# VectorE makes the low part of the hidden activations (hL) before the gate's index and the statistics of two tiles

### Which function is being tuned?

```python
edge_index = jnp.stack([src, dst])
x = x + gnn(_layernorm(x), edge_index, W, b)
    # norm = dis[row] * dis[col];  h = x @ W.T + b
    # relu(segment_sum(norm[:, None] * h[row], col))
x = x + ffn(_layernorm(x)[None], Wg, bg, W1, b1, W2, b2, Ws1, bs1, Ws2, bs2)[0]
    # weights, selected = top_k(x @ Wg + bg, 2); weights = softmax(weights)
    # h = relu(x @ W1[e] + b1[e]);  y = h @ W2[e] + b2[e]
    # out = sum over the two selected experts of weight * y
    #     + 0.5 * (relu(x @ Ws1 + bs1) @ Ws2 + bs2)
```

### What does the change do?

VectorE's low3 (hL of tile s-5) moves from behind the gate's one-hots to directly behind low1 (aL) and the mean and variance of the edges' rows, ahead of the gate's index, the statistics of x of tile s+2, the statistics of x1 and the one-hots. Every other instruction and wait is kept.

```diff
@@ -1405,6 +1405,8 @@
                     add_sums(s.back(-1))
                 if prepared:
                     edge_mean_var(prepared)
+                if s.back(S_T3).exists():
+                    low3(s.back(S_T3))
                 if g.exists():
                     gate_index(g)
                 if s.back(-2).exists():
@@ -1414,8 +1416,6 @@
                     stats_x1(s.back(S_STATS))
                 if g.exists():
                     gate_same(g)
-                if s.back(S_T3).exists():
-                    low3(s.back(S_T3))
                 if s.back(-2).exists():
                     mean_var(0, s.back(-2))
                 if s.back(S_STATS).exists():
```

### What did one profiled run look like?

The page is one execution under the profiler, slowest core; times in us unless marked ns, Lnnn a source line. Parts: engine busy times, 40 slices in busy tenths (PEclk is TensorE's granted clock), DMA queues, the critical chain, the costliest instruction groups (busy, mean ns, idle before and its releaser), DMA issues.

```text
span 692.3 us, 14693 instructions
## 1 busy us (share of the span) xinstructions
PE 644.9 (93%) x3677; PEld 543.5 (79%) x3677; DVE 527.6 (76%) x1657; ACT 353.3 (51%) x723; POOL 431.2 (62%) x1138
## 2 busy tenths in 40 slices
PE   2866899999999999999999999999999999999985
PEld 2645787888888888887888888888888888888874
DVE  7987787877777777777777776777777777777754
ACT  1336565555655655655445444544454445454531
POOL 5456777777777777777755555555555555555551
PEclk9978999999999999999999999999999999999999
DMA  7430545444444544445433332233223322331101
GB/s 184 117 107 16 159 128 174 153 137 137 137 137 156 163 154 151 139 151 161 142 92 92 112 116 91 92 120 106 91 91 116 112 91 95 118 106 47 47 30 50
DMA packets 45867, 79.94 MB, mean 115 GB/s; under 512 B 11190, under 2 KB 11319, under 8 KB 45842
## 3 DMA queue, kind: packets, MB, share of 16 engines
q1 hardware_dynamic: 44082, 73.90, 33.4%
q0 software_dynamic: 1760, 5.77, 3.3%
HBM read 48.34 MB, written 31.31 MB: 115 GB/s over the span
## 4 chain that ended last, share of the span: by engine, by line
PE 86%; DVE 6%; issue 3%; POOL 2%; ACT 2%; DMA 0%; SPq 0%; ACTq 0%; POOLq 0%; DVEq 0%
PE bank L974 70%; PE bank L968 5%; PE bank L999 5%; PE bank L959 2%; PE bank L1016 2%; DVE both L1152 1%; PE bank L1017 1%; DVE both L1167 1%; DVE st L1194 1%; DVE hot_own L1234 1%; POOL rstd L558 0%; DMA cst<-constants_dram 0%; DVE both L1367 0%; PE bank L955 0%; PE bank L931 0%
## 5 line engine op out<-in xcount | busy, mean ns | idle before, releaser
L974 PE MATMUL bank<-wH,split 128*128 128x512 f32 x632 | 212.2, 397 | 0.0
L974 PE MATMUL bank<-w1H,split 128*128 128x296 f32 x632 | 143.1, 300 | 1.1 <-DVE split L1316 1.1
L974 PEld LDWEIGHTS bank<-wH,split 128*128 128x128 f32 x632 | 119.5, 189 | 25.4
L974 PE MATMUL bank<-wL,split 128*128 128x512 f32 x316 | 125.2, 396 | 0.0
L807 ACT ACTIVATE w_nat<-both,shift,scale 128x512 f32<-128x512 f32 x79 | 64.4, 816 | 96.2 <-POOL shift L568 96.1
L800 ACT ACTIVATE both<-bank,dis 128x512 f32<-128x512 f32 x79 | 54.4, 688 | 113.1 <-PE bank L974 113.1
L974 PEld LDWEIGHTS bank<-w1H,split 128*128 128x128 f32 x632 | 107.4, 189 | 5.1 <-issue 1.5
L1331 DVE COPY lg<-bank 128x8 f32<-128x8 f32 x79 | 13.1, 166 | 123.1 <-PE bank L974 122.9
L618 POOL TENSOR_TENSOR both<-both,xr 128x512 f32<-128x512 f32 x79 | 102.0, 1291 | 1.4
L974 PE MATMUL bank<-w1L,split 128*128 128x296 f32 x316 | 88.7, 300 | 0.0
L610 POOL TENSOR_TENSOR pick<-same,gw 128x16 f32<-128x16 f32 x79 | 17.0, 216 | 106.4 <-DVE same L1345 104.9
(11 more groups left out here) (192 smaller groups left out, 1425.8 us busy)
## 6 DMA issues: line engine op xcount, KB each, us to landing
xr<-in_x_dram SPq DMA_DIRECT2D x78, 256.0 KB, 2.8
out_dram<-both SPq DMA_DIRECT2D x78, 256.0 KB, 2.1
win<-edge_rows SPq DMA_DIRECT2D x73, 258.0 KB, 2.8
edge_rows<-staged SPq DMA_DIRECT2D x18, 516.0 KB, 2.7
w_nat<-in_L_gnn_W_dram SPq DMA_DIRECT2D x1, 1024.0 KB, 6.7
edge_rows<-first_rows SPq DMA_DIRECT2D x2, 512.0 KB, 4.7
w_nat<-in_L_ffn_W_dram SPq DMA_DIRECT2D x4, 128.0 KB
w_nat<-in_L_ffn_W_dram SPq DMA_DIRECT2D x1, 512.0 KB
```

What stands on the lines that cost most here:

```text
L974: last = mm(out, l, r, start=(i == 0), stop=(i == len(groups) - 1))
```

### How long did it take before?

| | |
|---|---|
| time, median of 3 runs | 692.61 us (692.6 to 694.55) |
| the profiled execution: its own time, its span | 694.11 us, 692.3 us |
| TensorE busy | 644.9 us, 93% |
| VectorE busy | 527.6 us, 76% |
| ScalarE busy | 353.3 us, 51% |
| GpSimd busy | 431.2 us, 62% |
| share of the chain of waits that ended last | TensorE 86%, VectorE 6%, issue 3%, GpSimd 2%, ScalarE 2% |
| granted clock of TensorE, 140 to 620 us | 1.00 of full speed |
| from one T1 to the next, tile without staging | 401.31 to 409.00: 7.69 us |
| the same, even staging tile | 236.26 to 244.04: 7.78 us |
| z1 of that tile done, its transposes (T2) | 243.59, 244.81 |
| gate weights (g3v) done, VectorE's use of them begins | 405.82, 406.43 |

### What did the forecast say?

TensorE was taken to bound the kernel, pausing at F2 for hL. 11.1 us (79 tiles) plus 7.7 us (15 odd staging tiles) gave 18.8 us, or 673.8 us; some 4 us taken back gave 677.5 us, range 673 to 684.

### Faster or slower?

The kernel now needs 2.6% less time.

The changed kernel takes 674.97 us (median of 4 runs, 674.23 to 675.55) where the kernel before takes 692.61 us (692.52 to 694.55): a ratio of 0.974, 95% interval 0.972 to 0.976, or 17.6 us less. The profiled executions differ by more, 692.3 to 673.0 us of span, because the profiled run of before was itself 1.5 us over its median (694.11 us).

The account below looks back on a forecast made before the run.

Parts of the forecast that it names:

- The main cause: At the start of F2, TensorE waits for hL; moved forward, hL is done 1.4 us before F2 wants it.
- The size in a tile without staging: F2's start in tiles without edge preparation: late hL costs 0.14 us a tile; over 79 tiles, 11.1 us.
- The size in the staging tiles: F2's start in odd tiles with edge preparation: pause 0.51 us longer, 15 tiles, 7.7 us; 0.79 us a pair.
- The payback: Staging tiles: one-hots and GpSimd's gate weights, norms and z1 come 0.42 us later, using up slack; some 4 us taken back.
- The start and the drain: First and last tiles: no term of their own, counted at 0.14 us a tile like all others.
- The forecast of slower: GpSimd's chain turns critical in 30 staging tiles, 0.42 us each, hL's gain lost there: 699.5 us; chance of slower 0.03.

### Why was the prediction right, and where its sizes were off?

**The main cause held.** The forecast said that TensorE bounds the kernel, that the second FFN product (F2) waits in every tile for hL (the low part of the hidden activations, which VectorE makes), and that hL in front ends that wait: 677.5 us, measured 674.97. The kernel became faster because this wait is gone, and runs show it from three sides. With VectorE's order left alone and only TensorE's wait for hL moved to the first product that reads it (the late wait in what follows), the kernel took 667.6 us and each tile without preparation of the edges' rows (staging) 7.50 us, the same as with hL in front (7.68 before). With hL moved only half of the way the tile was also at 7.50 us, so it is a threshold: what arrives before the first weights are loaded is early enough. With hL 0.14 us later than before, a tile paid 0.12 us and the kernel took 701.9 us.

**The size in a tile without staging: 0.14 us forecast, 0.18 measured.** The forecast took a late start of 0.07 us and another 0.07 us to the next start from one tile. Over the 40 tiles without staging that makes 5.6 us, and 7.0 were measured. Five of them stood at the loop's turn, where VectorE reached hL later, and took 0.1 us more before: 0.5 of the missing 1.4 us; with 1.5 us of slack that no longer counts. The rest, 0.02 us a tile, is spread over F2 and F1.

**The size in the staging tiles: a pair of them was forecast to lose 0.79 us of waits; it was 0.95.** That is what a pair gained (15.97 to 15.02 us) with the late wait on TensorE and nothing else changed. The step that mis-sized it took the row's idle time of 0.51 us for the delay. But a matmul is shown with 0.40 us while the next starts 0.23 us behind it, so an idle time hides 0.17 us of delay. In an odd tile of the kernel before, the last four products with W are

```profile
231.30 1.10 PE L974 MATMUL bank<-wH,split 128*128 128x512 f32 x4
```

and start 0.23 us apart, the last at 232.00; F2 started at 232.91, so there were 0.91 us where 0.23 were due, 0.68 us of delay. That accounts for 0.10 of the missing 0.16 us; the rest is of the kind seen in the other tiles.

**The payback: 4 us forecast, 5.2 us measured, and by the way that was named.** The forecast had the gate's one-hots (masks that VectorE makes, and that GpSimd turns into the gate's weights) come 0.42 us later, GpSimd's gate weights and norms with them, and the slack used up that z1 (the normed input of the first layer, made by ScalarE) had before TensorE's transposes of it in the staging tiles. It named some 4 us for this without working them out.

- That VectorE's order is the cause is shown: with hL in front and the late wait besides, the 30 staging tiles still took 230.5 us; with hL behind the one-hots and the late wait, 225.3 us.
- How much the transposes pay is in the same traces: with hL in front the second of them started 0.18 us later behind the tile's start in an odd and 0.16 us in an even tile, 0.34 of the 0.35 us by which a pair is longer (15.37 and 15.02).
- The delay arises in the odd tile. There the one-hots came 0.59 us later behind the tile's start (its first transpose) than with the late wait alone, as a mean of the odd tiles: 0.33 for hL ahead of them (0.42 forecast), and 0.26 because VectorE's aL (the low part for W) waited for ScalarE's aH, which the edge copies behind the later z1 had pushed back, as the forecast added. So this detail is part of the price, though hL itself was still done 0.8 us before F2's weights were loaded (226.00, 226.80).
- GpSimd stood idle for these one-hots, 1.07 us instead of 0.75, and z1 was ready 0.61 us later, where it had 0.4 us to spare. In the even tile GpSimd did not wait for the one-hots (0.08 us idle before it uses them); it ran without a pause, 0.41 to 0.44 us late, and z1 with it.
- With the one-hots put right behind hL, ahead of both statistics, GpSimd's idle time before them was 0.08 us in the odd tile too, and the transposes began 0.76 us behind the tile's start in odd and even tiles, as with the late wait; with hL in front they began at 0.90 and 0.87. So the one-hots' lateness carries the payback. That kernel was no faster than 673.1 us because its even tiles lost 0.27 us elsewhere, at the first layer's product.

**The start and the drain** were taken at 0.14 us a tile like all others, 1.1 us for eight tiles; 1.6 us were measured. At the end, where tiles have no product of W to cover VectorE's work, F2 waited 1.85, 1.25, 1.69 and 1.14 us for hL before and 1.05, 0.70, 1.49 and 1.14 us after, 1.55 us less.

Sum by windows: 14.2 us of waits gone in staging (11.9 forecast), 7.0 in the 41 tiles behind it (5.7), and 1.6 at the start and in the drain (1.1), 22.8 us where the forecast had 18.8; less 5.2 us paid back, where its sum had 3.7. That leaves 17.6 us. Both sizes were too small and cancelled in part, so it is partly luck that the forecast lies only 2.5 us off. The forecast of slower, in which GpSimd's chain would cost 0.42 us a staging tile and the gain be lost, did not come: the chain cost 0.35 us a pair.

### What carries over to other kernels?

When the busiest engine waits for an operand, look at both ends of the wait. Here the product reads hL only in its fifth of seven matmuls; moving the wait there gave 25.0 us, while moving the producer forward gave 17.6, as something else had to go behind it. Measure a stall by the distance between starts and not by the idle time in a row when durations overlap. And in-order work brought forward is free only as long as what it displaces has slack in every stage: here it had enough in the tiles without staging and not in the 30 staging tiles.

### What did the runs show of the hardware?

VectorE's one-hots (two inputs in SBUF, 128x16) took 0.18 us in 78 of the 79 tiles of the kernel before. With the one-hots put right behind hL they met GpSimd's 128x512 subtraction from SBUF in every even staging tile, began 0.20 to 0.25 us behind its start, took 1.08 to 1.13 us and ended with it. The one tile left in the kernel before is such a meeting too, and took 1.28 us:

```profile
78.96 1.30 POOL L622 TENSOR_TENSOR staged<-g_z,staged 128x512 f32<-128x512 f32 x1
79.03 1.28 DVE L1345 TENSOR_TENSOR same<-cst,top_i 128x16 f32<-128x16 f32 x1
```

Other operations of VectorE that met the same subtraction in the kernel before did not stretch: the index (0.16 us), the statistics (0.68) and aL, which reads PSUM and SBUF (0.69). The Trainium skill describes a port pair that VectorE and GpSimd share as an exclusive lock, held for a whole instruction and wanted by VectorE for two SBUF inputs (page "SBUF — State Buffer", section "SBUF: two separate sides"); these traces agree for the one-hots, with 1.12 and 1.28 against 0.18 us.

In the profiled run of before, TensorE's granted clock fell in the drain, to 0.50 (1.2 of 2.4 GHz). The timeline and two windows of before (columns as above), then the same place after:

```profile
671.50 0.47 PE L974 MATMUL bank<-w2H,hH 128*128 128x512 f32 x1 [1.85 <-DVE hL L1321]
```

```profile
672.00:675.00 3.00, 3.00 (x9) 2.42 (x9) 0.61 (x4) 0.81 (x1) 1.05 (x4) 0.50 0.00 0
673.00:677.00 4.00, 4.00 (x22) 3.68 (x21) 0.39 (x3) 0.81 (x1) 0.21 (x2) 0.71 0.00 0
```

```profile
654.14 0.47 PE L974 MATMUL bank<-w2H,hH 128*128 128x512 f32 x1 [1.05 <-DVE hL L1321]
```

Before, behind a wait of 1.85 us, F2's third to seventh product followed each other 0.42 us apart until 674.30 and 128x296 products 0.25 us apart until 675.29, where 0.235 and 0.137 us are usual at a clock of 1.00: 2.49 us for six steps from 671.81 on that take 1.4, and 0.99 for four that take 0.55, so 1.5 us lost. That is the amount by which this run lay over the median; after, with a wait of 1.05 us at that place, the clock stayed at full speed. That the shorter wait is what kept it up is not shown: no run isolates it, and a wait of 1.69 us later in the drain of before left the clock at 1.00. Nor does it fall in every execution of the kernel before: of 14 further ones, seven had a mean granted clock of 0.985, as the profiled one, and took 693.9 to 695.1 us; the other seven had 0.988 to 0.990 and took 692.0 to 692.6 us.
